# Neighbourhood attention on one core: values as the stationary operand in four column tiles, row sums from masked blocks of ones, heads chosen inside the projection

## The chip, the cores and the metric

The kernel runs on one core of a Trainium2 chip. TensorE (PE in the profile; its weight loads are listed apart as PEld) multiplies a stationary operand, loaded first, with a moving one that streams through, and writes PSUM. VectorE (DVE) and ScalarE (ACT) read and write PSUM and SBUF, GpSimd (POOL) works on SBUF alone, and SyncE (SP) issues DMAs here. The metric is the device time in microseconds of one execution.

## The reference, cut to what matters

An image batch of 8 x 128 channels x 56 x 56 goes through a neighbourhood attention (16 heads of 8 channels, 7 x 7 keys for each pixel) with a projection and a residual, and then through a mixture of 8 experts.

```python
qkv = (xf @ qkv_w.T).reshape(B, H, W, 3, h, d)       # h = 16 heads, d = 8
for a in range(7):
    for c in range(7):
        l = einsum('bhijd,bhijd->bhij', q, kac) + bias
attn = softmax(logits, axis=-1)                       # over the 49 neighbours
out = sum over a, c of attn[..., t, None] * vac
y = out.reshape(B, H, W, C) @ proj_w.T + proj_b
x = x + y                                             # then layer norm and the experts
```

## The kernel before, in words

The attention stage takes the image in 56 pairs of strips (`PAIRS`). A strip is 4 rows of 56 pixels (`STRIP` = 224), cut into 14 tiles of 4 x 4 pixels (`NQ` = 16 queries). A tile's queries see a window of 10 x 10 = 100 keys (`NKEY`). Two tiles make a unit, 7 units a strip (`UNITS`), 14 units a pair (`UPP`), 784 units in all.

The code is one long list for each engine, written out for all pairs; there is no scheduler. Inside a pair every engine walks over the unit number m = 0 to 13. For each m, TensorE does in this order:

- `scores` of unit m (L513): 12 bf16 matmuls, each over 64 rows of the array, in turn on the upper and the lower half. It gives 100 scores for each of 128 rows (8 heads x 16 queries), for two tiles and two blocks of 8 heads.
- `transposes` of unit m - 3 (L522): four fp32 transposes of the softmax numerators, so that keys lie on partitions (`pt`, 100 x 4 x 128, after ScalarE's copy `t_evict`, L1068).
- `weigh` of unit m - 4 (L536): four fp32 matmuls, each with a block of `pt` (100 x 128) as the stationary operand and 65 columns of the value window `vwin` as the moving one: 64 channels of the block's 8 heads and a column of ones, which gives the row's sum. Every row (head, query) thus gets the values of all 8 heads of its block, of which it wants its own alone. The profile lists each fp32 matmul other than a transpose as two loads and two matmuls.
- at fixed m a further step: for a coming pair the layer norm and the q, k, v projections (m = 1, 3, 8, 9, 10, 12; L456, L461, L471, L477, L481, L487), for an earlier pair the router (m = 4, 5, 10; L560, L566, L576 to L581).
- at m = 6 and 13 `fold_heads` (L549) of a strip: 28 bf16 matmuls with `fold_b`, which collect the rows of the heads into channels; at m = 1 and 8, two m later, `proj` (L494), one fp32 matmul of 224 columns with `proj_w_sb`.

VectorE follows `weigh` for the unit m - 5: `sums` takes the reciprocal of the sums (L692), `own_head` multiplies it with a 0/1 mask of the row's own head that lies in PSUM (L699), `pick` multiplies the 256 values of a row with that (L709, tile `om`). Ahead of these it adds bias to the scores and takes the row's minimum of the negated sum (L681, tile `nmx`), on which ScalarE's exponentials and the next `scores` wait. GpSimd splits `om` into a bf16 part and its rest `oml` (`split_l`, L961) for `fold_heads`; ScalarE copies the folded strip to `osb` (`o_evict`, L1075) for `proj`. The values of a pixel lie in HBM as a row of 129 numbers (`VW`), and SyncE fetches the windows from there (`windows`).

Of the kernel before, what the change touches and what calls it, by code (L numbers as in the profile page):

```python
# [33 lines left out]
TS = 4  # L34
KW = TS + KSZ - 1
NKEY = KW * KW
NQ = TS * TS
# [11 lines left out]
VW = 2 * 64 + 1  # L49
# [9 lines left out]
TURN = 128 + NQ + 8 + 128  # L59
# [17 lines left out]
L_T, L_V, L_P, L_H, L_F = 3, 4, 5, 6, 7  # L77
# [5 lines left out]
AVW = 66  # L83


def build(nc, x, qkv_w_t, rpb, proj_w_t, proj_b, w_router, w1, b1, w2, b2, cst, win, cst2, out):
# [9 lines left out]
    with ExitStack() as ctx:  # L96
# [21 lines left out]
        fold = cst_sb[:, 128:128 + NQ]  # L118
        own = cst_sb[:, 128 + NQ:128 + NQ + 8]
        avg = cst_sb[:, 128 + NQ + 8:TURN]  # L120
# [23 lines left out]
        def asb(name, shape, dt=FP32):  # L144
# [30 lines left out]
        rec = asb("rec", [128, 4])  # L175
        orec = asb("orec", [128, 4, 8])
        fold_b = asb("fold_b", [128, NQ], BF16)
        oml = asb("oml", [128, 2, UNITS, 4, 64], FP16)
        om = asb("om", [128, 2, UNITS, 4, 64])
        osb = asb("osb", [C, 2, STRIP])  # L180
# [33 lines left out]
        om_h = om[:].bitcast(BF16)[:, :, :, :, 1::2]  # L214
# [6 lines left out]
        ps_val = [bank[i][:, 0:4 * AVW].rearrange("p (a k) -> p a k", a=4)[:, :, 0:64] for i in (4, 5)]  # L221
        ps_sum = [bank[i][:, 64:64 + 2 * 2 * AVW].rearrange("p (t c) -> p t c", t=2)[:, :, 0:2] for i in (4, 5)]
        ps_own = [bank[i][:, 320:352].rearrange("p (k h) -> p k h", k=4) for i in (4, 5)]
# [4 lines left out]
            x_in mean_done xc_done sq_done sub_done th_done oml_done  # L228
            var_done ve_done root_done spread_done xn_done q_done q_h q_out k_done k_h k_out v_done v_out v_store q_exp0 q_exp1
            v_in0 v_in1 s_done max_done exp_done t_done av_done rec_done orec_done om_done  # L230
            o_done o_out proj_done proj_out bias_out near_in0 near_in1 xres_in0 xres_in1 x1_store0 x1_store1
# [4 lines left out]
        with nc.Block() as block:  # L236
# [34 lines left out]
            FOLD, EVICT, PROJECT = UNITS - 1 + L_F, UNITS + L_F, UNITS + L_F + 1  # L271
# [30 lines left out]
            def _(sp):  # L302
# [66 lines left out]
                def body(I, J, par):  # L369
# [20 lines left out]
                    windows(J, 1, tail and J == PAIRS - 1)  # L390
                    if more:
# [3 lines left out]
                    load_res(J, 0)  # L395
# [37 lines left out]
            def _(pe):  # L433
# [3 lines left out]
                pe.wait_ge(s["zeroed"], 2)  # L437

# [86 lines left out]
                def weigh(J, m, par):  # L525
                    n = UPP * J + m
                    st, u = divmod(m, UNITS)
                    pe.wait_ge(s["th_done"], n + 1)
                    if u == 0:
                        pe.wait_ge(s[f"v_in{st}"], WIN_DMAS * J + WIN_DMAS)  # L530
                    if not (isinstance(n, int) and n < 2):
                        pe.wait_ge(s["om_done"], n - 1)
                    for t in range(2):
                        for blk in range(2):
                            at = (2 * t + blk) * AVW - blk
                            mm = pe.matmul(bank[4 + m % 2][:, at:at + 65], pt[:, m % 2, 2 * t + blk, :],  # L536
                                           vwin[:, st, 2 * u + t, 64 * blk:64 * blk + 65], start=True, stop=True)
                    mm.then_inc(s["av_done"], 1)

                def fold_heads(J, st):  # L540

                    pe.wait_ge(s["oml_done"], UPP * J + UNITS * (st + 1))
                    if not (isinstance(J, int) and J == 0 and st == 0):
                        pe.wait_ge(s["proj_out"], 2 * J + st)
                    if st == 0 and not early(J, 2):
                        pe.wait_ge(s["r_cap"], J)
                    for t in range(NTILE):
                        for n, part in enumerate((om_h, oml)):
                            mm = pe.matmul(ps_o[:, t * NQ:(t + 1) * NQ],  # L549
                                           part[:, st, t // 2, 2 * (t % 2):2 * (t % 2) + 2, :].rearrange("p b c -> p (b c)"),  # L550
                                           fold_b[:], start=n == 0, stop=n == 1)
                    mm.then_inc(s["o_done"], 1)
# [36 lines left out]
                def body(I, J, par):  # L589
                    if J is not None:  # L590
                        pe.wait_ge(s["k_out"], J + 2 if not isinstance(J, int) else min(J + 2, PAIRS))
                    for m in range(UPP):
# [12 lines left out]
                        if J is not None:  # L605
                            for d, step in ((FOLD, fold_heads), (PROJECT, proj)):
                                if strip_ends(J, m, par, d):
                                    step(*strip_ends(J, m, par, d))
                pairs(pe, body)
                for m in range(L_F + 2):  # L610
# [3 lines left out]
                    for d, step in ((FOLD, fold_heads), (PROJECT, proj)):  # L614
                        if strip_ends(PAIRS, m, PAIRS % 2, d):
                            step(*strip_ends(PAIRS, m, PAIRS % 2, d))
# [6 lines left out]
            def _(v):  # L623
                v.memset(qexp[:, 0].rearrange("p s t h q -> p (s t h q)"), 0.0).then_inc(s["zeroed"], 1)
                v.memset(qexp[:, 1].rearrange("p s t h q -> p (s t h q)"), 0.0).then_inc(s["zeroed"], 1)
                v.memset(vrow[:, :, 64:65], 1.0).then_inc(s["pad_zero"], 1)
# [4 lines left out]
                v.tensor_copy(fold_b[:], fold)  # L631
                for i in range(2):
                    v.tensor_copy(ps_own[i], own.unsqueeze(1).to_broadcast([128, 4, 8]))
# [52 lines left out]
                def sums(J, m, par):  # L686
# [3 lines left out]
                    if not (isinstance(n, int) and n < 1):  # L690
                        v.wait_ge(s["orec_done"], n)
                    v.reciprocal(rec[:].rearrange("p (t b) -> p t b", t=2), ps_sum[m % 2]).then_inc(s["rec_done"], 1)  # L692

                def own_head(J, m, par):
                    n = UPP * J + m
                    v.wait_ge(s["rec_done"], n + 1)
                    if not (isinstance(n, int) and n < 1):
                        v.wait_ge(s["om_done"], n)
                    v.tensor_tensor(orec[:], ps_own[m % 2], rec[:].unsqueeze(2).to_broadcast([128, 4, 8]), ALU.mult)\  # L699
                        .then_inc(s["orec_done"], 1)  # L700

                def pick(J, m, par):
# [3 lines left out]
                    v.wait_ge(s["orec_done"], n + 1)  # L706
                    if u == 0 and not (isinstance(J, int) and J == 0):
                        v.wait_ge(s["o_done"], 2 * J + st - 1)
                    v.tensor_tensor(om[:, st, u].rearrange("p a (h d) -> p a h d", d=HD),  # L709
                                    ps_val[m % 2].rearrange("p a (h d) -> p a h d", d=HD),  # L710
                                    orec[:].unsqueeze(3).to_broadcast([128, 4, 8, HD]), ALU.mult).then_inc(s["om_done"], 1)
# [88 lines left out]
                def body(I, J, par):  # L800
                    for m in range(UPP):
                        st, u = divmod(m, UNITS)
                        if J is not None:
# [7 lines left out]
                            if old:  # L811
                                own_head(*old)
                                pick(*old)
# [13 lines left out]
                for m in range(L_F + 2):  # L827
                    if m < L_P:
                        sums(*back(PAIRS, m, PAIRS % 2, L_P))
                    if m < L_P:  # L830
                        own_head(*back(PAIRS, m, PAIRS % 2, L_P))
                        pick(*back(PAIRS, m, PAIRS % 2, L_P))
# [54 lines left out]
            def _(g):  # L887
# [10 lines left out]
                g.wait_ge(s["pad_zero"], 2)  # L898
# [58 lines left out]
                def split_l(J, m, par):  # L957
                    n = UPP * J + m
                    st, u = divmod(m, UNITS)
# [525 lines left out]
```

## Time and profile before

| | |
|---|---|
| time, median of three runs | 2884.0 us (2880.19 to 2891.1) |
| the profiled execution, its own time | 2888.97 us |
| its span, first to last instruction | 2887.1 us |
| PE busy, share of the span | 2611.9 us, 90% |
| DVE, ACT, POOL busy | 76%, 73%, 55% |
| attention stage | to about 2100 us |
| experts | about 2145 to 2740 us |
| summing of the experts' rows | to the end |

Busy shares are means over these three stages. A stage is to be read by itself: which engine is without gaps in it, and what the others wait for. A matmul's row in the profile lasts from its start until its result has landed; matmuls overlap, so the distance between two starts tells what one costs, not the length of one. Line numbers of the changed kernel differ by some lines from those of before.

### The profile page before, as it was taken

The numbers are of one execution on the slowest core, as the hardware profiler recorded it, in microseconds if no ns is written. First come the engines' busy times: TensorE is split into PE (matmuls) and PEld (weight loads), VectorE is DVE, ScalarE is ACT, GpSimd is POOL, SyncE is SP. The second block draws the span as 40 slices with busy tenths as digits, with TensorE's granted clock in tenths as the row PEclk, the third lists the DMA queues.
The fourth block names the chain that finished last, engine by engine and source line by source line (L and its number), as shares of the span: only waits on it lengthen the run. The fifth ranks groups of instructions, "written<-read, shape, count | busy, mean of one in ns | idle before, by whom it ended". The sixth has DMA issues, their size and how long they took to land. (4 is left out here: it accounts for less than half of the span.)

```text
span 2887.1 us, 100193 instructions
## 1 busy us (share of the span) xinstructions
PE 2611.9 (90%) x31450; PEld 2177.2 (75%) x31451; DVE 2207.1 (76%) x11775; ACT 2095.4 (73%) x5724; POOL 1583.7 (55%) x2025
## 2 busy tenths in 40 slices
PE   3789999999999999999999999999939999999733
PEld 2578888888888888888888888888826666677522
DVE  2458888888888888888888888888758888888656
ACT  0358888888888888888888888888837777777500
POOL 2025555555555555555555555556657777777700
PEclk9689999999999999999999999999969999999955
DMA  2476665666666566666656656666475445445398
GB/s 46 105 138 127 130 133 128 134 131 133 132 134 132 130 131 130 130 131 134 132 128 128 129 128 129 133 130 128 108 134 124 116 117 118 114 118 114 91 277 243
DMA packets 713929, 377.36 MB, mean 131 GB/s; under 512 B 422528, under 2 KB 669984, under 8 KB 713504
## 3 DMA queue, kind: packets, MB, share of 16 engines
q1 hardware_dynamic: 660704, 235.97, 44.0%
q10 hardware_dynamic: 24192, 81.67, 8.6%
q0 software_dynamic: 28608, 54.48, 6.3%
q8 instruction: 214, 3.51, 0.6%
q14 instruction: 211, 1.73, 0.2%
HBM read 233.43 MB, written 98.11 MB: 115 GB/s over the span
## 5 line engine op out<-in xcount | busy, mean ns | idle before, releaser
L1060 ACT ACTIVATE pr<-sc,nmx 128x100 f32<-128x100 f32 x3136 | 921.6, 370 | 49.7 <-DVE nmx L681 49.0
L961 POOL TENSOR_TENSOR oml<-om 128x256 f16<-128x256 f32 x784 | 479.9, 612 | 768.2 <-DVE om L709 759.5
L536 PE MATMUL bank<-vwin,pt 100*128 100x65 f32 x6272 | 802.3, 271 | 6.5 <-issue 6.2
L536 PEld LDWEIGHTS bank<-vwin,pt 100*128 100x128 f32 x6272 | 770.5, 194 | 11.6 <-issue 6.8
L681 DVE CUSTOM_DVE_ANT_0 sc<-bank,near 128x100 f32<-128x100 f32 x3136 | 633.6, 257 | 182.9 <-PE bank L513 165.1
L1068 ACT ACTIVATE pt<-bank 100x512 f32<-100x512 f32 x784 | 460.8, 588 | 177.1 <-PE bank L522 168.1
L1404 ACT ACTIVATE work<-bank,b_sb 128x512 f32<-128x512 f32 (+1 forms) x735 | 436.7, 700 | 167.5 <-PE bank L1280 165.7
L1386 POOL DMA_INDIRECT yrows<-ye,meta x420 | 449.7, 1071 | 154.6 <-issue 109.8
L522 PE MATMUL bank<-cst_sb,pr 128*100 128x128 f32 x3136 | 509.9, 286 | 0.0
L929 POOL DMA_INDIRECT xrows<-rows,idx x448 | 433.9, 969 | 114.8 <-issue 74.5
L513 PE MATMUL bank<-kimg,held 64*128 64x100 bf16 (+1 forms) x9408 | 382.6, 214 | 56.8 <-DVE nmx L681 53.6
L513 PEld LDWEIGHTS bank<-kimg,held 64*128 64x128 bf16 (+1 forms) x9408 | 254.0, 95 | 170.0 <-issue 78.1
L1331 DVE TENSOR_TENSOR work<-work 128x512 bf16<-128x512 f32 x420 | 290.2, 691 | 103.4 <-ACT work L1404 93.8
L522 PEld LDWEIGHTS bank<-cst_sb,pr 128*100 128x100 f32 x3136 | 312.3, 129 | 75.3 <-ACT pr L1060 0.3
L709 DVE TENSOR_TENSOR om<-bank,orec 128x256 f32<-128x256 f32 x784 | 332.4, 424 | 26.7
L1280 PE MATMUL bank<-xT,held 128*128 128x512 bf16 x1260 | 291.3, 381 | 49.6 <-DMA xT<-xrows 41.8
L1294 PEld LDWEIGHTS bank<-held,work 128*128 128x128 bf16 x5040 | 290.1, 98 | 24.9 <-issue 0.5
L1294 PE MATMUL bank<-held,work 128*128 x5040 | 298.4, 219 | 0.0
L681 DVE DVE_READ_ACCUMULATOR2_ANT nmx<- 128x1 f32 x3136 | 259.4, 83 | 1.4
L1280 PEld LDWEIGHTS bank<-xT,held 128*128 x1260 | 115.2, 98 | 190.7 <-issue 65.8
L699 DVE TENSOR_TENSOR orec<-bank,rec 128x32 f32<-128x32 f32 x784 | 150.1, 191 | 27.2
L1314 PE MATMUL bank<-cst_sb,ys 112*128 112x112 f32 x224 | 56.5, 407 | 102.7 <-DVE ys L1360 102.7
(132 smaller groups left out, 2990.8 us busy)
## 6 DMA issues: line engine op xcount, KB each, us to landing
vwin<-v_pix SPq DMA_DIRECT2D x1120, 60.5 KB
near<-bias_rows ACTq DMA_DIRECT2D x112, 600.0 KB, 4.8
work<-yrows SPq DMA_DIRECT2D x112, 224.0 KB, 3.9
held<-qring SPq DMA_DIRECT2D x896, 14.0 KB
v_pix<-vrow SPq DMA_DIRECT2D x56, 225.8 KB
xin<-in_x SPq DMA_DIRECT2D x56, 224.0 KB
xres<-in_x SPq DMA_DIRECT2D x112, 112.0 KB
x<-xres SPq DMA_DIRECT2D x112, 112.0 KB
```

The lines of the kernel that those rows point to most:

```text
L513: mm = pe.matmul(ps_s[blk][:, t, :], q_, kh_[rows_], start=n == 0, stop=n == 2)
L522: mm = pe.transpose(ps_t[m % 2][0:NKEY, k * 128:(k + 1) * 128], pr[:, ring(m, par), k, :], ident)
L536: mm = pe.matmul(bank[4 + m % 2][:, at:at + 65], pt[:, m % 2, 2 * t + blk, :], vwin[:, st, 2 * u + t, 64 * blk:64 * blk + 65], start=True, ...
L681: i = v.tensor_tensor_reduce(out=sc[:, ring(m, par), k, :], in0=ps_s[k % 2][:, k // 2, :], in1=near[:, st, ct, k, :], scale=-1.0, scalar=- ...
L929: g.indirect_dma_start(out=xrows, out_offset=bass.IndirectOffsetOnAxis(ap=idx[:, par, j, n:n + 1], axis=0), in_=rowsi[:, par, j, n, :], in ...
L961: g.tensor_tensor(oml[:, st, u], om[:, st, u], om_h[:, st, u], ALU.subtract).then_inc(s["oml_done"], 1)
L1060: i = a.activation(pr[:, r, k, :], sc[:, r, k, :], ACT.Exp, bias=nmx[:, r, k:k + 1], scale=-1.0)
L1068: i = a.activation(pt[:, m % 2].rearrange("p a q -> p (a q)"), ps_t[m % 2][0:NKEY, :], ACT.Copy)
L1280: mm = pe.matmul(ps_h[f][:, :], a_[:, w], xT[:, r % XR, part, :], start=n == 0, stop=n == 2)
L1294: mm = pe.matmul(o[:, g * C:(g + 1) * C], a_[:, slot, tok], b_[:, w], start=f == 0 and g == 0 and n == 0, stop=f == FC - 1 and g == 3 and ...
L1386: g.indirect_dma_start(out=yrows, out_offset=bass.IndirectOffsetOnAxis(ap=meta[:, r, q, 1:2].bitcast(U32), axis=0), in_=ye[:, r % XR, q, : ...
L1404: j = a.activation(h[:, slot], ps_h[f][:, :], ACT.Relu, bias=b1_sb[:, bass.ds(e * FC + f, 1)])
```

## The change

`weigh` swaps its operands. The stationary operand is now a block of 32 channels of the value window (100 x 32), the moving one the 64 columns of `pt` that belong to the four heads (`GH`) of these channels. The result (32 channels x 64) goes to one of four groups of 32 partitions of PSUM; the built program gives each such matmul a tile of 128 rows x 32 columns of the array, at column 0, 32, 64 or 96. Channels lie on partitions now. The row sums come from 16 more matmuls: the stationary operand `sel` is a 100 x 32 block of zeros with ones in the 8 columns of one head, the moving one the 32 columns of that head; the four heads of a group accumulate, so that each channel gets the sum of its own head.

VectorE divides 128 numbers of a partition by 32 sums (`divide`) in place of `own_head` and `pick`. The choice of the own head moves into `proj`: four accumulating matmuls, each with `proj_w_sb` masked to every fourth head (`proj_g`) as the stationary operand. `fold_heads`, `split_l` and `o_evict` go. `proj` moves to m = 0 and 7. The row of values in HBM has 128 numbers, ScalarE copies it out in one instruction instead of two, and SyncE issues the first residual load of a pair ahead of the spreading of q.

```diff
-VW = 2 * 64 + 1
+VW = C
+GH = 4
-    FOLD, EVICT, PROJECT = UNITS - 1 + L_F, UNITS + L_F, UNITS + L_F + 1
+    PROJECT = UNITS + L_P + 2
...
     def proj(J, st):
-        pe.wait_ge(s["o_out"], 2 * J + st + 1)
-        pe.matmul(ps_o, proj_w_sb[:], osb[:, st], start=True, stop=True)\
-            .then_inc(s["proj_done"], 1)
+        pe.wait_ge(s["om_done"], UPP * J + UNITS * (st + 1))
...
+        for h in range(GH):
+            mm = pe.matmul(ps_o.rearrange("p (r t c) -> p r t c", r=TS, c=TS), proj_g[:, h, :],
+                           on[:, st, :, h, :].rearrange("p t (r c) -> p r t c", c=TS),
+                           start=h == 0, stop=h == GH - 1)
+        mm.then_inc(s["proj_done"], 1)
...
     def weigh(J, m, par):
...
+        keys = pt[:, m % 2].rearrange("k (t b) q -> k t (b q)", t=2)
+        o = bank[4 + m % 2]
         for t in range(2):
-            for blk in range(2):
-                at = (2 * t + blk) * AVW - blk
-                mm = pe.matmul(bank[4 + m % 2][:, at:at + 65], pt[:, m % 2, 2 * t + blk, :],
-                               vwin[:, st, 2 * u + t, 64 * blk:64 * blk + 65], start=True, stop=True)
+            for g in range(4):
+                mm = pe.matmul(o[32 * g:32 * g + 32, t * 64:t * 64 + 64], vwin[:, st, 2 * u + t, 32 * g:32 * g + 32],
+                               keys[:, t, 64 * g:64 * g + 64], start=True, stop=True)
+        for h in range(GH):
+            for g in range(4):
+                own_ = 64 * g + NQ * h
+                mm = pe.matmul(o[32 * g:32 * g + 32, 128:160].rearrange("p (t q) -> p t q", t=2), sel[:, h, :],
+                               keys[:, :, own_:own_ + NQ], start=h == 0, stop=h == GH - 1)
         mm.then_inc(s["av_done"], 1)
-    def fold_heads(J, st):
...
-        for t in range(NTILE):
-            for n, part in enumerate((om_h, oml)):
-                mm = pe.matmul(ps_o[:, t * NQ:(t + 1) * NQ],
...
-    v.reciprocal(rec[:].rearrange("p (t b) -> p t b", t=2), ps_sum[m % 2]).then_inc(s["rec_done"], 1)
-    v.tensor_tensor(orec[:], ps_own[m % 2], rec[:].unsqueeze(2).to_broadcast([128, 4, 8]), ALU.mult)\
...
+    v.reciprocal(rec[:], ps_sum[m % 2]).then_inc(s["rec_done"], 1)
...
+    v.tensor_tensor(on[:, st, 2 * u:2 * u + 2], ps_val[m % 2].rearrange("p (t h q) -> p t h q", t=2, h=GH),
+                    rec[:].rearrange("p (t q) -> p t q", t=2).unsqueeze(2).to_broadcast([128, 2, GH, NQ]),
+                    ALU.mult).then_inc(s["om_done"], 1)
...
-    g.tensor_tensor(oml[:, st, u], om[:, st, u], om_h[:, st, u], ALU.subtract).then_inc(s["oml_done"], 1)
```

On TensorE, in the middle of the attention stage, this stood before around m = 8: the second half of a fold (each row one matmul; `oml` and `om` are its two parts), and then units with a further step behind `weigh` (L471 spreads the layer norm's factor, L494 is the projection).

```order
L549 MATMUL bank<-fold_b,oml 128x16
L549 MATMUL bank<-fold_b,om 128x16
L549 MATMUL bank<-fold_b,oml 128x16
L513 MATMUL bank<-kimg,held 128x100 x12
L522 MATMUL bank<-cst_sb,pr 100x128 x4
L536 MATMUL bank<-vwin,pt 128x65 x4
L513 MATMUL bank<-kimg,held 128x100 x12
L522 MATMUL bank<-cst_sb,pr 100x128 x4
L536 MATMUL bank<-vwin,pt 128x65 x4
L471 MATMUL bank<-cst_sb,rstd 128x112 x4
L494 MATMUL bank<-osb,proj_w_sb 128x224
```

The same place in the changed kernel, where L517 are the scores, L526 the transposes, L541 the values, L546 the sums, L496 the projection and L468 the spreading:

```order
L517 MATMUL bank<-kimg,held 128x100 x12
L526 MATMUL bank<-cst_sb,pr 100x128 x4
L541 MATMUL bank<-pt,vwin 32x64 x8
L546 MATMUL bank<-pt,sel 32x32 x16
L496 MATMUL bank<-on,proj_g 128x224 x4
L517 MATMUL bank<-kimg,held 128x100 x12
L526 MATMUL bank<-cst_sb,pr 100x128 x4
L541 MATMUL bank<-pt,vwin 32x64 x8
L546 MATMUL bank<-pt,sel 32x32 x16
L468 MATMUL bank<-cst_sb,rstd 128x112 x4
```

Behind each group of four transposes there are now 24 matmuls where there were four, the fold is gone, and a projection of four matmuls stands one unit earlier, behind a unit of its own.

On VectorE, behind the bias and minimum of a unit (L681), stood before:

```order
L681 ISA sc,nmx<-bank,near 128x100
L681 ISA nmx 128x1
L692 RECIPROCAL rec<-bank 128x4
L699 TENSOR_TENSOR orec<-bank,rec 128x32
L709 TENSOR_TENSOR om<-bank,orec 128x256
```

and now stands there (L678 is the bias):

```order
L678 ISA sc,nmx<-bank,near 128x100
L678 ISA nmx 128x1
L689 RECIPROCAL rec<-bank 128x32
L698 TENSOR_TENSOR on<-bank,rec 128x128
```

The mask's product is gone, the reciprocal is eight times as wide, and the last product half as wide as before.

## Rows read from the trace of the kernel before

**Rows 1.** The page, busy time and share of the span by engine.

```profile
PE 2611.9 (90%) x31450; PEld 2177.2 (75%) x31451; DVE 2207.1 (76%) x11775; ACT 2095.4 (73%) x5724; POOL 1583.7 (55%) x2025
```

**Rows 2.** Windows of attention and experts: us, busy by engine (count), PEclk, DMA share, GB/s.

```profile
1000.00:2000.00 1000.00, 980.40 (x12634) 863.13 (x12631) 820.59 (x5502) 835.62 (x2529) 562.55 (x797) 1.00 0.62 131
2160.00:2700.00 540.00, 532.27 (x5888) 378.18 (x5886) 434.13 (x689) 407.62 (x687) 420.47 (x393) 1.00 0.51 118
```

**Rows 3.** Waits from 400 to 2100 us: total us, times, longest.

```profile
POOL oml L961 <- DVE om L709: 606.3, 544, 2.8
...
DVE sc L681 <- PE bank L513: 118.7, 340, 1.6
...
PE bank L513 <- DVE nmx L681: 31.7, 46, 0.7
```

**Rows 4.** Timeline of PE, one pair: start us, length us, count behind x.

```profile
1011.46 0.60 PE L560 MATMUL bank<-cst_sb,xt 128*112 128x128 f32 x4
1011.99 0.49 PE L513 MATMUL bank<-kimg,held 64*128 64x100 bf16 x12
1012.41 0.64 PE L522 MATMUL bank<-cst_sb,pr 128*100 128x128 f32 x4
1012.90 1.00 PE L536 MATMUL bank<-vwin,pt 100*128 100x65 f32 x8
1013.74 0.90 PE L566 MATMUL bank<-wrm,xt 128*112 128x8 f32 x8
...
1016.29 0.17 PE L549 MATMUL bank<-fold_b,om 128*128 128x16 bf16 x1
...
1016.97 0.17 PE L549 MATMUL bank<-fold_b,oml 128*128 128x16 bf16 x1
1017.07 0.47 PE L513 MATMUL bank<-kimg,held 64*128 64x100 bf16 x12
...
1017.95 1.00 PE L536 MATMUL bank<-vwin,pt 100*128 100x65 f32 x8
1018.88 0.49 PE L513 MATMUL bank<-kimg,held 64*128 64x100 bf16 x12
...
1021.56 0.56 PE L494 MATMUL bank<-osb,proj_w_sb 128*128 128x224 f32 x2
1022.05 0.49 PE L513 MATMUL bank<-kimg,held 64*128 64x100 bf16 x12
...
1023.79 0.97 PE L477 MATMUL bank<-xn,qkv_w_sb 128*128 128x448 f32 x2
```

**Rows 5.** Timeline of the weight loads (PEld) in the same pair.

```profile
1012.79 0.97 PEld L536 LDWEIGHTS bank<-vwin,pt 100*128 100x128 f32 x8
1013.68 0.87 PEld L566 LDWEIGHTS bank<-wrm,xt 128*112 128x112 f32 x8
```

**Rows 6.** Groups of PE and PEld: count, busy us, mean ns of one.

```profile
L536 PEld LDWEIGHTS bank<-vwin,pt 100*128 100x128 f32 x6272 | 770.5, 194 | 11.6 <-issue 6.8 <-ACT pt L1068 0.2
...
L566 PEld LDWEIGHTS bank<-wrm,xt 128*112 128x112 f32 x448 | 49.9, 182 | 3.8 <-ACT xtr L1084 3.8
...
L513 PE MATMUL bank<-kimg,held 64*128 64x100 bf16 (+1 forms) x9408 | 382.6, 214 | 56.8 <-DVE nmx L681 53.6 <-issue 2.5
...
L477 PE MATMUL bank<-xn,qkv_w_sb 128*128 128x448 f32 x112 | 57.8, 599 | 2.1 <-DVE xn L651 2.1
...
L560 PE MATMUL bank<-cst_sb,xt 128*112 128x128 f32 x224 | 34.7, 278 | 0.0
```

**Rows 7.** Groups of VectorE and GpSimd: count, busy us, mean ns of one.

```profile
L961 POOL TENSOR_TENSOR oml<-om 128x256 f16<-128x256 f32 x784 | 479.9, 612 | 768.2 <-DVE om L709 759.5
...
L709 DVE TENSOR_TENSOR om<-bank,orec 128x256 f32<-128x256 f32 x784 | 332.4, 424 | 26.7
...
L699 DVE TENSOR_TENSOR orec<-bank,rec 128x32 f32<-128x32 f32 x784 | 150.1, 191 | 27.2
...
L692 DVE RECIPROCAL rec<-bank 128x4 f32<-128x4 f32 x784 | 139.4, 178 | 1.1 <-PE bank L536 0.6
```

More of the change, by code:

```diff
@@ L75 @@
     TABW += width_
-L_T, L_V, L_P, L_H, L_F = 3, 4, 5, 6, 7
+L_T, L_V, L_P = 3, 4, 5
 RING = 4
@@ L117, in build @@
         ident = cst_sb[:, 0:128]
-        fold = cst_sb[:, 128:128 + NQ]
-        own = cst_sb[:, 128 + NQ:128 + NQ + 8]
-        avg = cst_sb[:, 128 + NQ + 8:TURN]
+        own = cst_sb[:, 128:128 + GH]
+        avg = cst_sb[:, 128 + GH:TURN]
         proj_w_sb = sb("proj_w_sb", [C, C])
@@ L605, in body @@
                         if J is not None:
-                            for d, step in ((FOLD, fold_heads), (PROJECT, proj)):
-                                if strip_ends(J, m, par, d):
-                                    step(*strip_ends(J, m, par, d))
+                            if strip_ends(J, m, par, PROJECT):
+                                proj(*strip_ends(J, m, par, PROJECT))
                 pairs(pe, body)
-                for m in range(L_F + 2):
+                for m in range(PROJECT - UNITS + 1):
                     for d, step in ((L_T, transposes), (L_V, weigh)):
@@ L613, in _ @@
                             step(*back(PAIRS, m, PAIRS % 2, d))
-                    for d, step in ((FOLD, fold_heads), (PROJECT, proj)):
-                        if strip_ends(PAIRS, m, PAIRS % 2, d):
-                            step(*strip_ends(PAIRS, m, PAIRS % 2, d))
+                    if strip_ends(PAIRS, m, PAIRS % 2, PROJECT):
+                        proj(*strip_ends(PAIRS, m, PAIRS % 2, PROJECT))
                 for Q in (PAIRS - 2, PAIRS - 1):
@@ L625, in _ @@
                 v.memset(qexp[:, 1].rearrange("p s t h q -> p (s t h q)"), 0.0).then_inc(s["zeroed"], 1)
-                v.memset(vrow[:, :, 64:65], 1.0).then_inc(s["pad_zero"], 1)
+                v.memset(sel[:], 0.0).then_inc(s["ones_set"], 1)
+                v.wait_ge(s["ones_set"], 1)
+                for h in range(GH):
+                    v.memset(sel[:, h, HD * h:HD * h + HD], 1.0).then_inc(s["ones_set"], 1)
                 v.memset(ones_b[:], 1.0)
@@ L630, in _ @@
                 v.wait_ge(s["cst_in"], 16)
-                v.tensor_copy(fold_b[:], fold)
-                for i in range(2):
-                    v.tensor_copy(ps_own[i], own.unsqueeze(1).to_broadcast([128, 4, 8]))
+                v.wait_ge(s["w_in"], 48)
+                v.tensor_tensor(proj_g[:], proj_w_sb[:].unsqueeze(1).to_broadcast([C, GH, C]),
+                                own.unsqueeze(2).to_broadcast([C, GH, C]), ALU.mult).then_inc(s["split_w"], 1)
                 v.wait_ge(s["c_small"], 32)
@@ L826, in _ @@
                 pairs(v, body)
-                for m in range(L_F + 2):
+                for m in range(PROJECT - UNITS + 1):
                     if m < L_P:
@@ L979, in _ @@
                 pairs(g, body)
-                for m in range(L_H):
-                    split_l(*back(PAIRS, m, PAIRS % 2, L_H))
                 places_ = sorted(SCATTERS)
@@ L1143, in _ @@
                 pairs(a, body)
-                for m in range(L_F + 2):
+                for m in range(PROJECT - UNITS + 1):
                     if m < L_T:
```

96 lines of the change are left out of this document (27 added, 69 removed).

## The prediction

> **What bounds the kernel now.** I read the views from coarse to fine. The page's busy shares name PE first, at 90% of the span [rows 1]. The windows by stage then show where the rest of PE's time went: from 1000 to 2000 us PE is busy for 980 of 1000 us at the full clock (PEclk 1.00, the level of 2.4 GHz), VectorE for 821, ScalarE for 836, GpSimd for 563 [rows 2]. The experts' stage, which the change leaves alone, has 532 of 540 us of PE. The waits agree: in the attention stage the one wait of `scores` that recurs is that for VectorE's minima, 31.7 us in 46 times, about 0.7 us a pair; GpSimd's 606 us are spent waiting for work, and the 119 us are VectorE's, waiting for `scores` [rows 3]. So whatever is added to PE's list in the attention stage is paid in full, and whatever is taken off the other engines is worth 0.7 us a pair at most. The list repeats itself every 35.2 us, 56 times; I price the change as a sum over one pair.
>
> **What PE's work costs, from one pair's timeline.** Distances of starts count, not lengths.
>
> - `weigh` starts at 1012.90, what follows it over the whole array at 1013.74: 0.84 us. Where `scores` follows, it is 1017.95 to 1018.88: 0.93 us [rows 4]. Its eight loads of 128 fp32 columns take 0.97 us with 194 ns for the last, (0.97 - 0.194)/7 = 0.111 us each [rows 5, 6], and set this pace. Loads of 112 columns take (0.87 - 0.182)/7 = 0.098 us each. In proportion a load of 32 columns takes 28 ns, by the difference of the two widths 35; I take 32.
> - An fp32 matmul of 448 columns follows its first half after 0.97 - 0.599 = 0.37 us [rows 4, 6], 0.83 ns a column in each of the two. Four transposes of 128 columns last 0.60 with 0.278 for the last, 0.107 apart, 0.84 ns a column. So 64 columns take about 54, 32 columns 27; with 3 to 4 ns between two on the same place of the array I use 57 and 31 ns.
> - Load and matmul pairs come no quicker than this: the fold, 28 matmuls of 16 columns, runs from 1016.29 to 1016.97, 25 ns each. `scores`, 12 matmuls that alternate between two halves of the array, take (0.49 - 0.214)/11 = 25 ns each [rows 4, 6]. Smaller work or a second tile does not go below 25 anywhere in this trace.
> - Where the tile of the array changes, PE runs empty. The last fold matmul starts at 1016.97, `scores` at 1017.07: 0.10 us for a matmul of 16 columns. Behind the four 128-column transposes `scores` start 1011.99 - 1011.46 = 0.53 us after the first, that is 0.21 after the last instead of 0.11 [rows 4]. A change costs 0.10 us, and the first load behind it lies bare: the four transposes of L522 need 0.48 to `weigh` (1012.41 to 1012.90) against 4 x 0.107, another 0.05.
>
> **The change, part by part, for one pair.**
>
> - *The body of a unit.* 8 value matmuls and 16 for the sums, each two loads and two matmuls as the count of L536's loads shows (6272 for 784 x 4) [rows 6]: 48 pairs of load and matmul where there were 8. Both halves of an fp32 matmul go to the same column tile, one behind the other; if matmuls start in their order, as I take it, the next tile's first half can run beside the second half alone. A value matmul then costs 57 + 3 = 60 ns, 8 of them 0.48 us. A sum's matmul would cost 31 + 3 = 34, less than two pairs at 25 to 26; I take 52, 16 of them 0.84. Body: 1.32 us. No row shows column tiles, so both ends are wide. Without the 25 ns for a pair the sums take 16 x 36 = 0.58, body 1.06. With the loads of all tiles one after another, 48 x 32 = 1.53. With nothing side by side, 16 x 57 + 32 x 31 = 1.90. With all four tiles side by side in both halves, 2 x (2 x 57 + 9) + 4 x (2 x 31 + 9) = 0.53. I take 1.32, since the fold's and the scores' pace are the nearest rows.
> - *Changes of tile.* Transposes to `weigh` is a new one, 0.10. Behind `weigh`, 0.10 as now to `scores`, and new, with 0.05, ahead of a whole-array step. A unit's `weigh` takes 1.32 + 0.20 = 1.52 us. Followed by `scores` that is 1.52 - 0.93 = +0.59, followed by a further step 1.57 - 0.84 = +0.73.
> - *Eight units* with a further step in both kernels (m = 1, 3, 4, 5, 8, 9, 10, 12): 8 x 0.73 = +5.84. *Two* that `scores` follow in both (m = 2, 11): +1.18.
> - *The fold* (m = 6, 13) took 1017.07 - 1016.29 = 0.78 on top of 0.84 [rows 4]; now 1.52: 2 x (1.52 - 1.62) = -0.20.
> - *The projection.* Two halves of 224 columns at 0.19 leave m = 1 and 8: 2 x -0.39 = -0.78 (`scores` start 0.49 after it with the change of tile [rows 4]). Eight halves, 1.52, come in at m = 0 and 7, with their own change of tile: 2 x (1.52 + 0.05 + 1.52 + 0.10 - 0.93) = +4.52.
> - *Sum*: 5.84 + 1.18 - 0.20 - 0.78 + 4.52 = 10.56 us a pair, x 56 = +591 us.
> - *VectorE* loses the mask's product (191 ns); the last product falls from 256 to 128 numbers (424 to about 290, at (424 - 191)/224 = 1.04 ns a number), the reciprocal grows from 4 to 32 (178 to about 207) [rows 7]: -0.30 us a unit, 4.2 us a pair. With PE's pair longer the wait for minima goes: 0.7 x 56 = -39 us. This is all that VectorE's relief gives; ScalarE loses a copy in each strip and GpSimd its 480 us [rows 7], and on neither does `scores`, `transposes` or `weigh` wait.
> - *Edits at nothing.* `proj` at m = 0 and 7 needs the division of the strip's last unit, which VectorE does two units or more ahead. The first residual load is now ahead of the 16 DMAs that spread q and waits for a store issued at the head of the same pair; ahead of it on SyncE stands the window load, which waits till m = 3 in any case, and q is needed a whole pair later. Rows of 128 instead of 129 values move less. Should q come late, `scores` of a pair would wait and each us cost 56. The masks at the start are a few small instructions: +1 us.
>
> 2889 (the profiled execution, 5 us over the median) + 591 - 39 + 1 = 3442; I say **3440 us**.
>
> One rule speaks against the change as well. The Trainium skill, TensorEngine Tiling (Array Packing), Instruction Overhead, gives each matmul an overhead of about 60 cycles, so that a free dimension of 1 costs as much as one of 60, and advises against tiling what is small already. At 2.4 GHz that is 25 ns, an estimate from the page that the fold's 25 ns bear out; 48 of them are 1.20 us, by which the sum would be 3350.
>
> **The rivals.**
>
> - *Full concurrency (faster).* Four column tiles work side by side in both halves, body 0.53 us. Against the forecast that is 0.79 x 784 = -619, and the wait for minima comes back, +39: 2860. For it: `scores` show two halves of the array overlapping. Against it: 48 pairs in 0.53 us are 11 ns each, and no row has less than 25; also each unit's next `scores` would wait for VectorE. It decides once the body is below 1.32 - 10.56/14 = 0.57 us. The same page of the Trainium skill, Theoretical Speedup, promises up to 4x for a dimension of 32 or less, and that tiles load and multiply in parallel; no row here has column tiles.
> - *Overlap, and no 25 ns limit.* Body 1.06: 0.26 x 784 = -204, 3240. For it: the limit may hold for one place of the array alone.
> - *Loads share one way in.* Body 1.53: +165, 3605. For it: `weigh` is paced by its loads today. It also fits `scores` at 25 ns.
> - *One after another.* Body 1.90: +455, 3895. For it: no fp32 work in tiles is in the trace. Should loads not even run during matmuls, body 16 x (57 + 32) + 32 x (31 + 32) = 3.44, 5100 us. The Trainium skill, TensorE: Matmul & The Clock Gate, Part 3, lets a load overlap a running matmul only where the row group differs, which column tiles don't do; the fold's 25 ns, in which a load and a matmul of the same rows both fit, speak against it in this trace.
>
> **Chances and range.** Forecast 0.42, no 25 ns limit 0.16, shared loads 0.17, one after another 0.13 (0.02 of it at 5100), full concurrency 0.12. Slower: 0.42 + 0.16 + 0.17 + 0.13 = 0.88. Full concurrency at 2860 is 0.8% below 2884, its spread reaches into 0.5% (about what a measurement of this kernel can tell from no change): faster 0.10, same 0.02. The range runs from 3150, below the second case, to 3900, at the fourth; it leaves out 0.12 below and some 0.08 above.
>
> **What would show it.** In the changed kernel's timeline: a pair of 45 us; 0.48 us from the first value matmul to the first sum, 0.84 for the sums; starts of a sum's two halves 31 ns or more apart; 0.2 us between the last transpose and the first value matmul; 1.5 us for the projection; no wait of `scores` for minima. Value starts 10 ns apart over four tiles would show the first rival, loads at an even 32 ns the third. The prediction is wrong if PE is not what the pair waits for, or if instructions come too slowly to PE (gaps without a releaser), since its 31450 matmuls [rows 1] nearly double.

## Result, and the profile after

The changed kernel takes 2988.66 us (median of four runs, 2981.36 to 3006.51), the kernel before 2887.55 beside it on the same chip: ratio 1.035, 95% interval 1.0306 to 1.0394. It is slower, as predicted, by 101 us and not by some 550. The profiled execution takes 2982.87 us, its span 2981.0 (before 2887.1).

The page of the changed kernel, its busy line, the instruction queue (packets, MB, share) and two groups of VectorE:

```profile
PE 2607.9 (87%) x60242; PEld 1999.8 (67%) x60347; DVE 2105.9 (71%) x10993; ACT 2076.3 (70%) x5556; POOL 1109.4 (37%) x1241
q8 instruction: 440, 7.21, 1.1%
L689 DVE RECIPROCAL rec<-bank 128x32 f32<-128x32 f32 x784 | 276.8, 353 | 1.7 <-PE bank L546 1.1
L698 DVE TENSOR_TENSOR on<-bank,rec 128x128 f32<-128x128 f32 x784 | 228.7, 292 | 27.0
```

PE has nearly twice the matmuls of [rows 1] and is busy 4 us less. Windows of the changed kernel, with the columns of [rows 2]; before, 980 of 1000 us were busy here:

```profile
1000.00:2000.00 1000.00, 940.29 (x25739) 734.56 (x25740) 725.76 (x4817) 777.96 (x2303) 302.81 (x375) 1.00 0.57 124
```

So PE lost 40 us per 1000 that it did not have to lose before, at the full clock. Timeline of PE in the changed kernel, a unit that nothing disturbs (L517 scores, L526 transposes, L541 values, L546 sums, L478 a further step):

```profile
1205.32 0.49 PE L517 MATMUL bank<-kimg,held 64*128 64x100 bf16 x12
1205.74 0.64 PE L526 MATMUL bank<-cst_sb,pr 128*100 128x128 f32 x4
1206.32 0.43 PE L541 MATMUL bank<-pt,vwin 100*32 100x64 f32 x16
1206.56 0.48 PE L546 MATMUL bank<-pt,sel 100*32 100x32 f32 x32
1206.97 1.02 PE L478 MATMUL bank<-xn,qkv_w_sb 128*128 128x448 f32 x2
```

From the first value matmul to the further step pass 0.65 us, less than the 0.84 of before [rows 4]: 48 pairs of load and matmul in place of eight cost 0.19 us less. The values take 0.248 us of it and the 48 starts 0.529. By single records the value matmuls start in sets of four, 7 ns apart inside a set (1206.316, .323, .330, .336, then 1206.396), later sets 56 ns apart (1206.396, .452, .508), sets of sums 32 ns (1206.592, .624, .655): four column tiles at work side by side, in both fp32 halves.

The same kernel's PE timeline, one unit earlier:

```profile
1203.02 0.54 PE L541 MATMUL bank<-pt,vwin 100*32 100x64 f32 x15
1203.37 0.23 PE L546 MATMUL bank<-pt,sel 100*32 100x32 f32 x2
1203.40 0.22 PE L541 MATMUL bank<-pt,vwin 100*32 100x64 f32 x1
1203.40 1.04 PE L546 MATMUL bank<-pt,sel 100*32 100x32 f32 x30
```

The sums last 1.04 instead of 0.48, and no wait stands beside them. Waits of the changed kernel from 400 to 2100 us (total, times, longest):

```profile
PE bank L517 <- DVE nmx L678: 54.8, 91, 1.1
...
PE bank L546 <- issue: 22.3, 36, 2.2
```

The wait for minima, 31.7 us before [rows 3], has grown, and the sums stand still 36 times with no releaser. The wait for minima has one main place, the unit m = 12, once a pair. There VectorE itself stands idle for ScalarE's `kimg` before it comes to the minima. The changed kernel's timelines of VectorE and PE, then PE before:

```profile
1209.61 0.62 DVE L664 TENSOR_TENSOR kimg<-bank,kimg 128x448 f16<-128x448 f32 x1 [1.46 <-ACT kimg L1000]
1211.01 0.49 PE L517 MATMUL bank<-kimg,held 64*128 64x100 bf16 x12 [1.00 <-DVE nmx L678]
```

```profile
1030.39 0.49 PE L513 MATMUL bank<-kimg,held 64*128 64x100 bf16 x12 [0.71 <-DVE nmx L681]
```

From the start of the `weigh` ahead to these `scores` pass 1.78 us before and 1.73 after (medians of 44 or 45 pairs), while that `weigh` itself fell from 0.94 to 0.66: the minima come about when they came, and PE is there sooner. To add up the small gaps as well I took every distance between two starts on PE in some 45 pairs (400 to 2060 us), by the operation it begins with. "Undisturbed" is the 8th percentile of each kind times its count, so it holds no wait or gap but those that come in nearly every pair.

| us a pair | before | after |
|---|---|---|
| whole pair, measured | 35.25 | 37.32 |
| undisturbed: `weigh` | 12.14 | 9.18 |
| fold | 1.56 | 0 |
| transposes, to the first `weigh` | 6.69 | 8.01 |
| projection | 0.95 | 3.43 |
| scores | 5.56 | 5.56 |
| further steps | 7.11 | 7.94 |
| undisturbed, sum | 34.02 | 34.11 |
| stalls (pair less sum) | 1.23 | 3.21 |

**By this measure the work on PE is the same to 0.1 us a pair; the loss is 1.98 us of stalls.** One wait comes in every pair and so counts as work, that of `scores` behind the step L484 for minima:

```profile
1213.97 0.47 PE L517 MATMUL bank<-kimg,held 64*128 64x100 bf16 x12 [0.17 <-DVE nmx L678]
```

The distance from L484 to `scores` is 1.31 us, and 1.06 in the kernel below where this wait is absent (GpSimd selects); with these 0.25 us among the stalls the work is 0.15 us less than before and the stalls 2.2 more. The 1.98 times 56 are 111 us, with the work 116, against 94 of span; from the first `scores` to the last the two traces differ by 108. Of the 89 us in 45 pairs, gaps inside the sums' groups make 43, gaps in other groups some 15, `scores` waiting for minima 14 more than before, and `weigh` waiting for ScalarE's copy 12.

### The profile page after: what moved, and what is told of

It is laid out like the page before. It is cut to its first block and busy times, and to the rows that moved or that the text cites. A ratio compares the mean times of both kernels' runs of the same rounds, so it can differ in the third digit from the quotient of the medians.

```text
span 2981.0 us, 155255 instructions
## 1 busy us (share of the span) xinstructions
PE 2607.9 (87%) x60242; PEld 1999.8 (67%) x60347; DVE 2105.9 (71%) x10993; ACT 2076.3 (70%) x5556; POOL 1109.4 (37%) x1241
## 3 DMA queue, kind: packets, MB, share of 16 engines
q8 instruction: 440, 7.21, 1.1%
q14 instruction: 191, 1.56, 0.2%
## 5 line engine op out<-in xcount | busy, mean ns | idle before, releaser
L678 DVE CUSTOM_DVE_ANT_0 sc<-bank,near 128x100 f32<-128x100 f32 x3136 | 634.2, 258 | 184.6 <-PE bank L517 101.2
L526 PE MATMUL bank<-cst_sb,pr 128*100 128x128 f32 x3136 | 510.0, 286 | 2.8 <-issue 2.0
L517 PE MATMUL bank<-kimg,held 64*128 64x100 bf16 (+1 forms) x9408 | 385.9, 214 | 97.7 <-DVE nmx L678 82.0
L546 PE MATMUL bank<-pt,sel 100*32 100x32 f32 x25088 | 406.9, 198 | 34.3 <-issue 30.9
L517 PEld LDWEIGHTS bank<-kimg,held 64*128 64x128 bf16 (+1 forms) x9408 | 255.0, 94 | 246.9 <-issue 117.6
L546 PEld LDWEIGHTS bank<-pt,sel 100*32 100x32 f32 x25088 | 348.0, 112 | 46.6 <-issue 43.3
L526 PEld LDWEIGHTS bank<-cst_sb,pr 128*100 128x100 f32 x3136 | 312.2, 129 | 78.7 <-issue 2.8
L541 PE MATMUL bank<-pt,vwin 100*32 100x64 f32 x12544 | 342.9, 226 | 12.6 <-ACT pt L1039 8.1
L1239 PE MATMUL bank<-xT,held 128*128 128x512 bf16 x1156 | 267.8, 380 | 71.3 <-DMA xT<-xrows 41.8
L541 PEld LDWEIGHTS bank<-pt,vwin 100*32 100x32 f32 x12544 | 214.3, 109 | 159.8 <-issue 122.4
L689 DVE RECIPROCAL rec<-bank 128x32 f32<-128x32 f32 x784 | 276.8, 353 | 1.7 <-PE bank L546 1.1
L678 DVE DVE_READ_ACCUMULATOR2_ANT nmx<- 128x1 f32 x3136 | 261.1, 83 | 1.0
L698 DVE TENSOR_TENSOR on<-bank,rec 128x128 f32<-128x128 f32 x784 | 228.7, 292 | 27.0
```

The source lines that it names most:

```text
L517: mm = pe.matmul(ps_s[blk][:, t, :], q_, kh_[rows_], start=n == 0, stop=n == 2)
L526: mm = pe.transpose(ps_t[m % 2][0:NKEY, k * 128:(k + 1) * 128], pr[:, ring(m, par), k, :], ident)
L541: mm = pe.matmul(o[32 * g:32 * g + 32, t * 64:t * 64 + 64], vwin[:, st, 2 * u + t, 32 * g:32 * g + 32], keys[:, t, 64 * g:64 * g + 64], st ...
L546: mm = pe.matmul(o[32 * g:32 * g + 32, 128:160].rearrange("p (t q) -> p t q", t=2), sel[:, h, :], keys[:, :, own_:own_ + NQ], start=h == 0 ...
L678: i = v.tensor_tensor_reduce(out=sc[:, ring(m, par), k, :], in0=ps_s[k % 2][:, k // 2, :], in1=near[:, st, ct, k, :], scale=-1.0, scalar=- ...
L1239: mm = pe.matmul(ps_h[f][:, :], a_[:, w], xT[:, r % XR, part, :], start=n == 0, stop=n == 2)
```

## Experiments

Theory after the result: the gaps are PE's supply of instructions. The instruction queue brought 214 packets (3.51 MB) before and 440 (7.21 MB) now; 3.70 MB more for 57688 more loads and matmuls are 64 bytes each, so a packet of 16 KB holds 256. Between neighbouring gaps of over 0.15 us in `weigh`, 9 of 84 distances are 252 loads and matmuls; with the values split (below) 78 of 207 are 252 or 504. The rivals: VectorE's longer reciprocal, or the projection's load on PE. Ratios are to the kernel before on the same chip, except where "undisturbed" names the table's measure.

| kernel | time, us | ratio, 95% interval | pair | undisturbed |
|---|---|---|---|---|
| tile by tile | 3126.55 | 1.0822 (1.0765 to 1.0879) | 40.20 | 39.41 |
| wide sums | 2856.48 | 0.9885 (0.9835 to 0.9935) | 35.16 | 33.11 |
| one projection | 2922.05 | 1.009 (1.005 to 1.0129) | 36.52 | 31.84 |
| short reciprocal | 2981.99 | 1.032 (1.0293 to 1.0347) | 37.6 | 34.12 |
| split values | 3253.47 | 1.1249 (1.1188 to 1.131) | 42.40 | 34.39 |
| GpSimd picks | 2953.25 | 1.0244 (1.0207 to 1.028) | 36.68 | 31.59 |
| GpSimd selects | 2830.61 | 0.98 (0.9782 to 0.9818) | 34.52 | 31.14 |
| later projection | 2890.17 | 0.9972 (0.9927 to 1.0016) | 35.40 | 32.20 |
| wide sums, one projection | 2756.69 | 0.9495 (0.925 to 0.9739) | 33.15 | 30.85 |

In the later projection and in wide sums with one projection, the experts' rows also come by a plain transfer, untransposed. Their times hold that second edit, so that only their pairs are compared. Units with a gap are counted below, in whole pairs from 400 to 2060 us, where the starts of `weigh` take over 0.1 us more than undisturbed: 94 of 602 in the changed kernel.

**Tile by tile: is the order of the four tiles what brings the speed?**

```diff
-for t in range(2):
-    for g in range(4):
+for g in range(4):
+    for t in range(2):
...
-for h in range(GH):
-    for g in range(4):
+for g in range(4):
+    for h in range(GH):
```

> The changed kernel (2985 us) with the two loops of each group swapped: all matmuls of a column tile stand one behind the other, then those of the next tile. Same instructions, same result. Theory (each column tile takes its matmuls from the queue by itself, out of the written order): values and sums stay near 0.25 and 0.28 us, time within 30 us of 2985. Rival (matmuls start in written order, and only the alternation of tiles gives the overlap): nearly nothing overlaps, the unit's values and sums take up to 1.9 us instead of 0.53, up to 4000 us, at the least 3300.

The 48 starts now take 0.925 us. The PE timeline of this kernel shows which part:

```profile
1199.69 0.45 PE L541 MATMUL bank<-pt,vwin 100*32 100x64 f32 x16
1199.94 0.87 PE L546 MATMUL bank<-pt,sel 100*32 100x32 f32 x32
1200.74 1.02 PE L474 MATMUL bank<-xn,qkv_w_sb 128*128 128x448 f32 x2
```

The values still need 0.25 us. Their first starts are 0, 14, 27 and 40 ns, closer than the 56 that one tile needs between two, though written one tile after the other: PE must have begun other tiles ahead of a tile's second matmul. With eight sums matmuls in a row on one tile this goes less far: the sums' starts take 0.68 us instead of 0.28, 22 ns each (0.80 with the change of tile behind them). Order is worth 0.4 us a unit. The time lies between what theory and rival said: PE takes matmuls out of the written order, but not far enough ahead. With slower groups there are few gaps, 10 of 560 units, at the same 440 packets: it takes the pace, and not the number of instructions alone.

**Wide sums: half the instructions, as many columns.** Four matmuls of 128 columns with ones everywhere stand for the sixteen of 32, so 48 loads and matmuls a unit instead of 96. VectorE reads the first 32 sums, which are those of one head only.

```diff
-for h in range(GH):
-    for g in range(4):
-        own_ = 64 * g + NQ * h
-        mm = pe.matmul(o[32 * g:32 * g + 32, 128:160]..., sel[:, h, :], keys[:, :, own_:own_ + NQ], ...)
+for g in range(4):
+    mm = pe.matmul(o[32 * g:32 * g + 32, 128:256]..., sel[:, 0, :], keys[:, :, 64 * g:64 * g + 64], ...)
```

> The changed kernel with 4 matmuls for the sums of a unit instead of 16: the stationary operand is all ones, the moving one all 128 columns of a group's heads; VectorE reads the first 32 columns as before, so most numbers are divided by another head's sum. Loads and matmuls of a unit fall from 96 to 48, the streamed columns stay (sums about 0.22 us instead of 0.28). Theory (PE's gaps inside the groups of values and sums, some 57 us in 45 pairs, come from the supply of instructions): the gaps go, 70 us, and 30 us of shorter sums: 2885 to 2915 us. Rival (the gaps come from waits for other engines): the shorter sums alone, about 2955.

The page and the waits on PE of this kernel, 400 to 2100 us:

```profile
PE 2534.9 (89%) x41530; PEld 1796.4 (63%) x41531; DVE 2102.3 (74%) x10993; ACT 2068.5 (72%) x5556; POOL 1108.7 (39%) x1241
q8 instruction: 293, 4.80, 0.7%
```

```profile
PE bank L517 <- DVE nmx L676: 64.4, 94, 1.1
PE bank L541 <- ACT pt L1037: 14.2, 44, 0.8
```

The gaps inside `weigh` are gone (2 of 616 units) and so is their row. The pair is 2.16 us shorter than the changed kernel's, 1.00 of it work and 1.16 stalls, and the time is 29 us below the range of the theory. The wait for minima stays: the supply does not make it.

**Split values: a third more instructions, as many columns.** Each value matmul becomes two of 32 columns, 128 loads and matmuls a unit.

```diff
-for g in range(4):
-    mm = pe.matmul(o[32 * g:32 * g + 32, t * 64:t * 64 + 64], ..., keys[:, t, 64 * g:64 * g + 64], ...)
+for part in range(2):
+    for g in range(4):
+        mm = pe.matmul(... 32 columns, those of `part` ...)
```

> The changed kernel with each value matmul of 64 columns cut into two of 32: same result and streamed columns, 128 loads and matmuls in a unit instead of 96. Theory (instruction supply makes the gaps): the gaps grow by a half or more, with 25 us for the cuts themselves 3030 to 3110 us. Rival (gaps come from other engines): the cuts alone, about 3010 or less, and no more gaps inside the groups.

Timeline and waits on PE, then the windows of the attention stage:

```profile
1204.75 0.46 PE L542 MATMUL bank<-pt,vwin 100*32 100x32 f32 x32
1205.02 0.47 PE L548 MATMUL bank<-pt,sel 100*32 100x32 f32 x30
1206.03 0.25 PE L548 MATMUL bank<-pt,sel 100*32 100x32 f32 x2 [0.53 <-issue]
```

```profile
PE bank L548 <- issue: 73.7, 93, 2.8
PE bank L517 <- DVE nmx L680: 34.8, 43, 0.9
PE bank L542 <- issue: 19.0, 27, 1.7
```

```profile
400.00:2100.00 1700.00, 1524.65 (x47489) 1182.55 (x47488) 1091.61 (x7214) 1166.44 (x3448) 454.02 (x562) 0.95 0.51 111
```

The work grows by 0.28 us a pair, the pair by 5.08, and the time passes the range of the theory by over 140 us. The rows show two things: gaps without a releaser (in all, 246 of 532 units have a gap), and a granted clock of 0.95, which the theory had not counted. The wait for minima became shorter. With the wide sums this shows that the stalls go with the number of loads and matmuls at equal columns.

**Short reciprocal.** VectorE takes the reciprocal of 4 of the 32 sums; the others stay one.

```diff
-v.reciprocal(rec[:], ps_sum[m % 2])
+v.reciprocal(rec[:, 0:4], ps_sum[m % 2][:, 0:4])
```

> The changed kernel (2985 us) with the reciprocal taken of 4 of the 32 sums of a partition (the other 28 factors stay 1). Theory (part of the stalls, some 50 us, is scores waiting for VectorE's minima, and the reciprocal of 32, 353 ns instead of 178, keeps that wait alive): 25 to 45 us less, 2940 to 2960 us. Rival (instruction supply alone sets what is lost): within 10 us of 2985.

```profile
PE bank L517 <- DVE nmx L679: 54.7, 93, 1.0
PE bank L546 <- issue: 23.5, 31, 3.1
```

These are its waits on PE. VectorE has 125 us less to do in all (1981.1 against 2105.9), and both rows and the time are as before the edit. The reciprocal is not the cause.

**One projection.** One of the four accumulating matmuls is left, so the projection sees one head in four.

```diff
-for h in range(GH):
+for h in range(1):
```

> The changed kernel with one of the four accumulating projection matmuls of a strip (three heads of each four are left out of the result). Theory (the projection's six added halves of 0.19 us are paid in full, 128 us over 112 strips): 2855 to 2890 us. Rival (VectorE's minima or the instruction supply set the pair, so that the freed time turns into waiting): 2945 or more.

The work falls by 2.27 us a pair (127 us in 56), the time by 67, between theory and rival. Windows around one gap, and PE's timeline there:

```profile
1150.00:1155.00 5.00, 4.82 (x145) 3.52 (x144) 4.31 (x29) 4.77 (x16) 1.09 (x2) 1.00 0.99 229
1155.00:1160.00 5.00, 2.76 (x56) 1.58 (x54) 1.46 (x11) 1.83 (x4) 1.71 (x2) 0.80 0.28 88
1160.00:1165.00 5.00, 5.00 (x97) 3.46 (x100) 3.02 (x20) 3.35 (x11) 0.00 (x0) 0.51 0.17 49
1165.00:1170.00 5.00, 5.00 (x182) 4.17 (x171) 2.67 (x22) 4.01 (x12) 2.82 (x3) 1.00 0.30 74
```

```profile
1155.76 0.41 PE L546 MATMUL bank<-pt,sel 100*32 100x32 f32 x26
1158.42 0.33 PE L546 MATMUL bank<-pt,sel 100*32 100x32 f32 x6 [2.24 <-issue]
1158.67 1.86 PE L453 MATMUL bank<-xin,cst_sb 128*128 128x448 f32 x2
1160.47 0.68 PE L517 MATMUL bank<-kimg,held 64*128 64x100 bf16 x12
```

After a gap of 2.24 us without a releaser the granted clock is 0.51, the 1.2 GHz level, and the same steps take nearly twice as long (scores 0.61 us to the next step instead of 0.42). From 400 to 2060 us this kernel spends 130 us at that level in 26 stretches, the changed kernel 14 in 4. At half the speed the difference costs PE at most 58 us of the 60 missing. A gap thus costs a second time. But the gaps themselves have grown too, to these waits from 400 to 2100 us (before this edit 22.3 and 3.4):

```profile
PE bank L546 <- issue: 36.4, 33, 2.6
PE bank L517 <- issue: 13.8, 20, 2.0
```

How the 60 us divide between the two, and why this kernel falls so much oftener than the changed one, isn't settled.

**Wide sums, one projection: both at once.** The edits of the two kernels above, together, with the plain transfer.

> The kernel of e2_wide_sums (four sums matmuls of 128 columns with all ones, first 32 numbers read) with one projection matmul of the four, so heads are left out of the projection; the experts' rows come by a plain transfer of the same bytes, untransposed. Only the attention stage is compared, by the pair, which was 35.16 in e2. One matmul for four frees about 2.3 a pair on TensorE. If TensorE's supply of instructions was what swallowed half of this in e3, it is now given back nearly whole: 33.0 to 33.5. Rival: the wait for VectorE's minima (64 us in e2) swallows it: it grows by 40 us or more and the pair stays at 34.0 or above.

```profile
PE bank L517 <- DVE nmx L676: 66.4, 97, 1.2
```

2.26 us a pair less work gave 2.01, where the same edit gave 0.80 while instructions were short, and the wait for minima in its row is that of the wide sums. The theory's range, 33.0 to 33.5, holds; the rival, by which this wait swallows the gain, doesn't.

**GpSimd picks: the choice of the own head off TensorE.** GpSimd multiplies a strip with the mask and adds the heads up in two steps; one projection matmul follows at m = 1 and 8.

```diff
+g.tensor_tensor(on[:, st], on[:, st], own..., ALU.mult)
+g.tensor_tensor(on[:, st, :, 0:2], on[:, st, :, 0:2], on[:, st, :, 2:4], ALU.add)
+g.tensor_tensor(pk[:, st], on[:, st, :, 0], on[:, st, :, 1], ALU.add)
...
-for h in range(GH):
-    mm = pe.matmul(ps_o..., proj_g[:, h, :], on[:, st, :, h, :]..., start=h == 0, stop=h == GH - 1)
+mm = pe.matmul(ps_o..., proj_w_sb[:], pk[:, st]..., start=True, stop=True)
```

> The changed kernel with the choice of the own head on GpSimd (three instructions a strip: times the mask, and two additions) and one projection matmul a strip with the full weights, at m = 1 and 8; same result. PE's list is that of the run with one projection matmul (2922 us). Theory (what is off PE's list there is off here too, and GpSimd has room): 2905 to 2940 us. Rival (GpSimd's work slows VectorE or comes late for the projection): 2960 or more.

```profile
PE bank L514 <- DVE nmx L673: 96.5, 151, 1.0
PE bank L543 <- issue: 26.6, 36, 2.0
```

2.52 us a pair of work went, 0.64 of time came. The time lies between theory and rival. Its waits for minima are 42 us longer than the changed kernel's, its gaps are still there, and 82 us lie at the low clock.

**GpSimd selects: wide sums and this choice together.** The wide sums give the sums of all heads; VectorE only copies 256 numbers, GpSimd chooses values and sums, and VectorE takes reciprocal and product once a strip.

```diff
-v.reciprocal(rec[:], ps_sum[m % 2]).then_inc(s["rec_done"], 1)
-v.tensor_tensor(on[:, st, 2 * u:2 * u + 2], ps_val[m % 2]..., rec[:]..., ALU.mult)
+v.tensor_copy(on[:, st, :, 2 * u:2 * u + 2]..., bank[4 + m % 2][:, 0:256]...)
...
+v.reciprocal(pk[:, st, 1], pk[:, st, 1])
+v.tensor_tensor(pn[:, st], pk[:, st, 0], pk[:, st, 1], ALU.mult)
```

> Same result as the reference by another way: 4 wide sum matmuls with ones as in the wide-sums run (48 loads and matmuls a unit), VectorE only copies values and sums out, GpSimd picks the own head of both, VectorE takes the reciprocal and the product once a strip, one projection matmul. Theory (with instructions fewer and the projection short, PE's pair is 31 us of work and 1.5 to 2 us of waits for minima, against 35.25 before): 2700 to 2800 us. Rival (the longer way over GpSimd comes late for the projection, or GpSimd at over 70% of the pair holds up the scatters): 2850 or more, with PE waiting at the projection.

```profile
PE bank L514 <- DVE nmx L671: 71.3, 102, 1.4
PE bank L494 <- DVE pn L693: 48.3, 50, 7.5
PE bank L477 <- DVE qring L649: 17.3, 43, 1.1
```

It beats both kernels, with nothing left out: 2830.61 us, 2% below the kernel before, between theory and rival. Gaps in `weigh` are gone (2 of 602 units). The table's 31.14 holds the last two waits of these rows, which come in nearly every pair: from L467 to the projection 1.89 us pass where the kernel with GpSimd picks has 0.98, and the `weigh` ahead of L477 takes 0.99 instead of 0.58. So some 29.8 us a pair are work and 4.7 waits, 48 us of them in the stage for VectorE's product behind the choice (`pn`, L693), ahead of the projection.

**Later projection: give that choice a unit more.** The plain transfer comes with it.

```diff
-PICK0, PICK1, NORM, PROJECT, ADD = 9, 12, 14, 15, 16
+PICK0, PICK1, NORM, PROJECT, ADD = 9, 12, 14, 16, 17
```

> The kernel of e12_pool_select with the projection of a strip put one unit later (GpSimd's choice has more time) and the experts' rows brought by a plain transfer of the same bytes, untransposed, so the experts' part of the result is another one; only the attention stage is compared, by the pair. If the 48 us that TensorE waits for GpSimd's choice at the projection are a wait of their own, they go and the pair falls from 34.52 to between 33.6 and 34.0. Rival: VectorE's minima end last anyway; the wait for them grows by as much, and the pair stays within 0.25 of 34.52.

Both miss, the rival by less: the pair is 35.40. (The table's 32.20 again holds waits that come in every pair: from L467 to `scores` 2.62 us pass, 1.08 in the changed kernel.) Its waits on PE, and VectorE where the long one comes from:

```profile
PE bank L514 <- DVE nmx L671: 148.6, 178, 2.6
PE bank L494 <- DVE pn L693: 7.7, 1, 7.7
```

```profile
1214.32 1.54 DVE L689 RECIPROCAL pk<-pk 128x224 f32<-128x224 f32 x1
1215.89 0.39 DVE L693 TENSOR_TENSOR pn<-pk 128x224 f32<-128x224 f32 x1
1216.20 0.26 DVE L671 CUSTOM_DVE_ANT_0 sc<-bank,near 128x100 f32<-128x100 f32 x1
```

The wait for the projection is gone, that for minima has doubled. The reciprocal and product of a strip are 1.9 us in one piece ahead of a unit's minima, and without the projection `scores` stands there at once. `scores` waits 1.48 us at 1217, the granted clock from 1219 to 1222 is 0.50, and 124 us from 400 to 2060 lie at that level. To cut the 1.9 us into pieces wasn't tried.

## Why the prediction was right in sign and wrong in size

- **The failed step is the body of a unit, 1.32 us.** It rested on two choices: 25 ns as the least for a load and matmul, and matmuls of an fp32 pair in written order, so that the second half waits. The body is 0.53, 11 ns for a pair, which is what the first rival worked out. By this alone the predicted sum falls by 14 x 0.79 = 11.06 to -0.50 a pair. The 25 ns hold for the fold and the scores [rows 4, 6], which are no work on four column tiles. Not even the kernel that goes tile by tile is held to them: its sums start 22 ns apart on average, some of them 5. I carried a pace from work on the whole array and on its two halves to four column tiles. The rule of the Trainium skill that I weighed (TensorEngine Tiling (Array Packing), Instruction Overhead, 25 ns by an estimate) does not agree with this trace; the same page's Theoretical Speedup, up to 4x, and Key Properties, tiles that load and multiply in parallel, fit it.
- **Changes of tile** were right. From the last transpose to the first value pass 0.203 us, 0.21 foreseen; the last sum to what follows takes 0.126 to 0.128, 0.10 foreseen; five of the further steps end 0.05 later (L453 stands ahead of `scores` now and takes 0.05 more than L477, which did before), as the bare load was to cost. The distance behind L484 grew by 0.295 instead, of which 0.245 are the wait for minima shown above.
- **The projection** takes 1.71 us a strip up to the next `scores`, 1.67 foreseen (1.52 + 0.05 + 0.10).
- **VectorE** was half right: the product 292 ns against 290, but the reciprocal 353 against 207, so 148 ns a unit are saved and not 300. The short reciprocal shows that this costs no time here.
- **The wait for minima** was to vanish, -39 us; it grew. The forecast let the longer pair hide it; but the wait hangs mainly on one unit, where the minima come behind `kimg` as late as before and `weigh` became 0.28 us shorter, not longer. Neither the reciprocal (54.7 without) nor the supply of instructions (64.4 without gaps) makes it: from that `weigh` to `scores` 1.73 us pass with the short reciprocal and 1.78 with the wide sums, as in the two kernels compared.
- **The full-concurrency rival** had the mechanism and still missed, 2860 against 2989: its work is within 0.6 us a pair of the measured (-0.50 against +0.09), but it had no price for the gaps. The prediction named them, instructions that come too slowly to PE, among what would make it wrong, without a price. They make some 58 of the 89 us of added stalls, waits for minima and for ScalarE's copy the most of the rest: wide sums, with the gaps and 1.00 us of work removed, ends at 0.9885. In these runs loads and matmuls were removed or added together, so they alone do not tell fetching from some limit of loads. The single records of the instruction queue do, for the long gaps: of 29 gaps over 0.5 us inside `weigh` in the changed kernel, 24 end 1.2 to 1.7 us after a packet of that queue has landed, with one projection 32 of 32 and with split values 80 of 88, where 10% of all moments lie so. PE goes on when instructions have come. Of the 56 shorter ones (0.15 to 0.5 us) in the changed kernel only 16 end so; their cause rests on the runs above.

## What to carry to other kernels

Price work in column tiles by the columns of one tile in four, if neighbours in the list lie on different tiles, and not by the pace of small matmuls on one tile. Then count instructions in a burst: 96 loads and matmuls in 0.53 us left gaps here, 48 in 0.38 us and 96 in 0.93 us hardly any. At equal columns the wider instruction won, even where it computes sums that nobody needs. Where work comes off TensorE, look for the gaps that remain; a gap of 2.24 us was followed by the lower clock, and cost twice.

## What the runs showed of the hardware that was not expected

- PE starts matmuls of different column tiles out of their written order: a value matmul starts at 1203.40, behind sums at 1203.37 that are written after it; 6 of 624 groups from 400 to 2060 us show this. The Trainium skill, TensorE: Matmul & The Clock Gate, Part 3, has matmuls start in program order; this row differs.
- PE's instructions come in packets of 16 KB, 256 loads or matmuls each by the counts above, and 83 to 100% of its gaps over 0.5 us in three kernels end 1.2 to 1.7 us after one has landed.
- fp32 matmuls on four column tiles start 7 ns apart, loads included, and sets of four follow every 56 ns (64 columns) or 32 ns (32 columns).
- VectorE's reciprocal costs by the number: 178 ns for 4 [rows 7], 353 for 32, 1543 for 224; (353 - 178)/28 = 6.25 ns each, (1543 - 353)/192 = 6.2, six times a product's 1.04.
